# Second block: the product group of each beat ahead of the attention's weight and score tiles

**Trace summary.** How to read it: one execution, slowest core, us unless ns; L and a number is a source line. 1 busy time by engine, 2 the same in 40 slices (tenths; PEclk the granted TensorE clock), 3 DMA queues, 4 the chain that set the end, 5 groups by cost and what they waited for, 6 DMA issues and landing times.

```text
span 2048.9 us, 27877 instructions
## 1 busy us (share of the span) xinstructions
PE 1812.3 (88%) x9472; PEld 1225.5 (60%) x9472; DVE 1175.8 (57%) x3554; ACT 815.8 (40%) x1564; POOL 846.1 (41%) x873
## 2 busy tenths in 40 slices
PE   5898999998989997699888979999898999899987
PEld 3564556565655555477665656666566666666666
DVE  4645565565655532346555647566666767575765
ACT  2434445444444453365444433233333333333322
POOL 1104253433343453245535444544545454444432
PEclk8677999898999898899999989999999999999998
DMA  7515343424335100434544252424242333322223
GB/s 161 109 30 101 65 98 65 101 52 100 65 87 80 62 32 33 167 121 134 137 104 106 73 183 57 105 61 126 69 112 85 99 99 89 92 71 90 83 67 98
DMA packets 122033, 187.87 MB, mean 92 GB/s; under 512 B 16676, under 2 KB 75172, under 8 KB 121892
## 3 DMA queue, kind: packets, MB, share of 16 engines
q1 hardware_dynamic: 117284, 173.50, 34.1%
q0 software_dynamic: 4608, 12.59, 1.7%
HBM read 112.09 MB, written 32.00 MB: 70 GB/s over the span
## 4 chain that ended last, share of the span: by engine, by line
PE 30%; DVE 12%; POOL 7%; ACT 4%; issue 4%; DMA 2%; SPq 1%; ACTq 0%; POOLq 0%; DVEq 0%
PE l_ps L64 16%; PE l_ps L2663 3%; PE l_ps L2493 3%; PE l_ps L2538 2%; PE l_ps L2552 2%; DVE l_hidden L2244 1%; POOL l_rot L1876 1%; DMA s_pieces<-in_f_w_dram 1%; POOL l_h_hl L1943 1%; PE l_ps L2527 1%; DVE l_ps L2035 1%; DVE l_z L1993 1%; POOL s_rows L1937 1%; POOL l_x L1937 1%; PE l_ps L2647 1%
## 5 line engine op out<-in xcount | busy, mean ns | idle before, releaser
L64 PE MATMUL l_ps<-l_fxt,l_f_w 128*128 128x512 f32 x1584 | 443.8, 418 | 10.3 <-DVE l_f_w L1963 4.7
L64 PEld LDWEIGHTS l_ps<-l_fxt,l_f_w 128*128 128x128 f32 x1584 | 302.7, 198 | 89.9 <-issue 13.3
L746 DVE CUSTOM_DVE_ANT_0 l_ps<-l_ps,l_causal 128x128 f32<-128x128 f32 (+3 forms) x512 | 240.0, 513 | 151.4 <-PE l_ps L972 145.5
L1943 POOL TENSOR_TENSOR l_h_hl<-l_hidden,l_h_hl 128x512 fp32r<-128x512 f32 x96 | 131.7, 1373 | 270.0 <-ACT l_h_hl L2403 270.0
L2035 DVE CUSTOM_DVE_ANT_0 l_ps<-l_ps,l_band 128x192 f32<-128x192 f32 (+1 forms) x512 | 163.9, 362 | 129.4 <-PE l_ps L2538 128.4
L985 PE MATMUL l_ps<-l_q_st,l_k_st 50*128 50x128 f32 (+3 forms) x512 | 176.6, 409 | 23.2 <-DVE l_rowmax L746 13.3
L972 PE MATMUL l_ps<-l_k_st,l_q_st 48*128 48x128 f32 (+3 forms) x512 | 172.3, 418 | 18.4 <-issue 10.3
L2343 ACT ACTIVATE l_probs<-l_ps 128x320 f32<-128x320 f32 (+1 forms) x256 | 117.3, 458 | 134.1 <-PE l_ps L2527 69.0
L2663 PE MATMUL l_ps<-l_h_hl,l_f_w 128*128 128x512 f32 x576 | 154.4, 403 | 6.0 <-POOL l_h_hl L1943 6.0
L972 PEld LDWEIGHTS l_ps<-l_k_st,l_q_st 48*128 48x128 f32 x512 | 88.6, 210 | 111.7 <-issue 89.3
L2538 PE MATMUL l_ps<-l_k_st,l_q_st 48*128 48x192 f32 (+1 forms) x512 | 133.2, 314 | 23.9 <-ACT l_probs L2343 10.7
(11 more groups left out here) (233 smaller groups left out, 3390.2 us busy)
## 6 DMA issues: line engine op xcount, KB each, us to landing
l_f_w<-gu_scratch SPq DMA_DIRECT2D x68, 512.0 KB, 3.5
s_pieces<-in_f_w_dram SPq DMA_DIRECT2D x72, 256.0 KB, 4.1
l_f_w<-down_scratch SPq DMA_DIRECT2D x68, 256.0 KB, 3.2
l_q_st<-l_qk SPq DMA_DIRECT2D x96, 128.0 KB, 4.2
l_k_st<-l_qk SPq DMA_DIRECT2D x96, 128.0 KB, 6.4
l_q_st<-l_rot_hl SPq DMA_DIRECT2D x96, 128.0 KB, 4.4
gu_scratch<-l_o_hl SPq DMA_DIRECT2D x12, 512.0 KB, 5.0
s_rows<-in_f_tiles_dram SPq DMA_DIRECT2D x12, 384.0 KB, 5.4
```

The lines of the kernel that those rows point to most:

```text
L64: ins = pe.matmul(out, w[:, i, k, wcols], x[:, j, k, xcols], start=(n == 0), stop=(n == 3 * blocks - 1))
L746: ins = dve.tensor_tensor_reduce(out=tile, in0=tile, in1=causal[:, S - wide:S], scale=1.0, scalar=-3.0e38, op0=ALU.add, op1=ALU.max, accum ...
L1943: pool.tensor_tensor(h_hl[:, r, 1], hidden[:, r], raw(h_hl[:, r, 0]), ALU.subtract).then_inc(h_lo, 1)
```

**Starting point.**

- median of 3 runs: 2047.04 us (2043.72 to 2047.34)
- profiled execution, its own time: 2050.64 us
- its span: 2048.9 us
- TensorE busy: 1812.3 us (88%)
- VectorE busy: 1175.8 us (57%)
- GpSimd busy: 846.1 us (41%)
- ScalarE busy: 815.8 us (40%)
- mean granted TensorE clock: 0.919

**Reference program.**

```python
x = layernorm(x + attn1(x))     # 16 query heads, 4 key/value heads, rotary, |i - j| <= 32
x = layernorm(x + ffn1(x))
# attn1: per head
#   scores = q @ k.T / 4, masked to the band; attn = softmax(scores); ctx = attn @ v; out = ctx @ Wo
# ffn1: shared = (silu(x @ sg.T) * (x @ su.T)) @ sd.T                  # hidden size 512
#       routed = sum over 16 experts of (silu(x @ g_e) * (x @ u_e) * combine_e) @ d_e   # hidden size 64 each
#       combine: sigmoid router, best 2 of 4 groups, top 4 experts, weights normalised
# the last stage of block 0 (ffn0's expert) is computed in "passes" of 512 tokens:
#       relu(x @ w1[e] + b1[e]) @ w2[e] + b2[e]
```

**Change tried.**

`feed` is cut in two. `products`, with the group or groups of the beat, is called first in the beat; `feed` keeps the small work and stays last. The attention part of the beat lies between them.

```diff
                 for b in range(BEATS):
                     t = BEATS * (u - 1) + b - T_BEHIND
                     t = t if 0 <= t <= LAST_T + 3 else None
+                    products(st, u, b, use, steps)
                     weighs, scores = t is not None and t <= LAST_T, u < UNITS
                     if weighs or scores:
                         wt = use() if weighs else None
...
                     if b == 0 and 0 < u <= UNITS:
                         st.maxima(u - 1, use())
                     attention(st, u, n, odd, b, use)
-                    feed(st, u, b, use, steps)
+                    feed(st, u, b, use)
...
-        def feed(st, u, b, use, steps):
+        def products(st, u, b, use, steps):
 
             if u < FFN_BEHIND:
                 for g in range(2 if b % 8 == 7 else 1):
...
                             st.down(m - 1, TILES1 - 1)
                             st.fetch_down(ROUTED * m - 1 + STREAM)
                             st.output(m - 1)
+
+        def feed(st, u, b, use):
+
+
+            if u >= FFN_BEHIND:
+                m, half = divmod(u - FFN_BEHIND, 2)
                 if not half:
                     if b == 0:
                         st.logits_by_lane(m, use())
```

**Forecast.** TensorE, busy 88% of the span, was taken to set the pace. A loss of +7 to +11 us less a gain of 2.0 us and as much again summed to about +5 us, 2052 us; predicted 2051 us, range 2039 to 2064.

**Outcome.** Change in run time: +0.49%.

The changed kernel takes 2055.43 us in the median of 9 runs (2048.25 to 2063.59), against 2047.04 us (2040.46 to 2056.27) of 9 runs of the kernel before on the same chip. The ratio is 1.0049, 95% interval 1.003 to 1.0068: slower by half a per cent, outside of what the runs scatter by. The profiled execution took 2055.43 us, 4.8 us more than the profiled one of before; it shows about half of the median difference. One reason stands in the first 840 us, where the two kernels run the same instructions: the profiled execution of the changed kernel had 190 us at 1.2 GHz there, that of before 203 us.

What follows compares the result with a forecast made beforehand.

Steps and rivals of the forecast that it cites:

- No instruction is added or removed, so the steady part should keep its time.: Steady part: the loop's order of attention tiles and products stays on every engine, products one group ahead, so no time change.
- The cyclic order argument: Loop: the sequence attention tiles, products, attention tiles, products stays what it was on every engine, so the steady part keeps its time.
- priced at +7 to +11 us: Gate product directly behind the turned rows: 13 to 18 us idle in 8 sequences, less 6.4 us of before.
- the 13 to 18 us: TensorE's idle time ahead of the gate product in 8 sequences, about 1.6 us, perhaps 2.2 us, each.
- The gain of 4 us: Tiles no longer queue for a bank behind the turned rows: 2.0 us of waits on z, as much again in smaller ones.
- The other 2 us: Smaller waits of the tiles for a bank, estimated as much again as the 2.0 us of waits on z.
- since VectorE carries the same chain: Combine weights: TensorE's wait of 12.5 us stays, as VectorE's chain has the same work of TensorE beside it.
- the sum: Loss at the gate product less gain at the tiles: about +5 us, 2052 us.
- The rival: New pairing takes half of 22.3 us of GpSimd waits, gate's wait hides in other idle time: 2036 us; no separate chance given.

**Why the prediction was right in direction, and wrong in nearly every term.**

The change made the kernel slower by 0.49% (interval 0.3 to 0.68%), about 10 us. The forecast was 2051 us, 4 us slower, with slower as the likeliest outcome. The main cause of the outcome: the combine weights' group (four small VectorE instructions, then TensorE's turn of the result), moved behind the attention tiles. There GpSimd's subtraction for a hidden tile, and its instruction after that, run beside VectorE's cast and subtraction of the weights and stretch them from 0.20 and 0.22 us to 1.14 and 0.58 us; in six of the eight sequences TensorE's wait for them grows from about 2.0 to 2.8 us or more. From that wait on, TensorE runs 37.5 us at 1.2 GHz in the eight sequences together, against 20.5 us before. Three runs bear it out, each with one edit of the changed kernel. With GpSimd made to wait until the weights are done, and the order on every engine left as it is, the ratio to the kernel before falls from 1.0049 to 0.9947. With the same group one beat later it is 0.9918. With the wait filled by needless products it is 0.9968.

The profiles of all kernels, by what was changed. The two right columns are the time at 1.2 GHz, first the stretches that begin with or just behind the wait for the combine weights, then all from 870 us to the end. Each is one execution; in the first 840 us, where the kernel before and the changed one are the same, their executions differ by 13 us at 1.2 GHz, so small differences of the last column say nothing.

| kernel | ratio | wait for the combine weights, us | low clock behind it, us | low clock from 870 us, us |
|---|---|---|---|---|
| before | 1 | 15.9 | 20.5 | 113 |
| the change | 1.0049 | 20.8 | 37.5 | 126 |
| only the lead of the products | 0.987 | 10.9 | 10.2 | 85 |
| change, turned rows put back | 0.9981 | 20.8 | 23.9 | 92 |
| change, all small work but the turned rows put back | 0.9894 | 10.9 | 3.4 | 75 |
| change, combine group one beat later | 0.9918 | 9.6 | 0 | 66 |
| change, GpSimd kept off the weights | 0.9947 | 13.0 | 13.7 | 96 |
| change, wait filled | 0.9968 | 9.2 | 3.4 | 68 |

*"No instruction is added or removed, so the steady part should keep its time."* Wrong, and the largest miss. The cyclic order argument holds for the products and the tiles, but not for which kind of product meets which tile: the kinds go round in threes and twice a run two groups stand together. With only the lead of one beat kept, the kernel took 2024.47 us, ratio 0.987. Its waits for GpSimd's masked weights fell from 22.3 to 9.0 us, for the combine weights from 15.9 to 10.9 us, for the exponentials from 10.7 to 5.7 us at the score tile, and one sequence in the steady part took 107.2 us at full clock against 112.6 us at 0.97. So the change is a gain of 1.3% and a loss of 1.8%, and the measured 0.5% is what is left of both. Which of these waits gives the 1.3% was not taken apart by runs; the rows name them. In the profiles all of TensorE's waits from 870 us on sum to 101.7 us in place of 115.8, and the 28 us less at 1.2 GHz are worth, as an estimate, half of that, 14 us: the clock and the waits had a like share in the gain.

That the gate product now follows the turned rows at once and waits for them, priced at +7 to +11 us: the mechanism is there. The gate product waits 1.46 us, 8 times, 11.7 us. That is below the 13 to 18 us that I had before the old waits are taken off. Against the 8.0 us of before (6.4 at the score tile and 1.6 at a product) it is +3.7 us. With the turned rows alone put back the ratio fell by 0.68%, from 1.0049 to 0.9981; with the combine group already back, the same move gave 0.24%. The intervals are too wide to say that these two differ, or that the second is more than nothing. In the first of the two the low clock behind the combine weights fell too, from 37.5 to 23.9 us; why it depends on the turned rows, the runs do not say.

The gain of 4 us, from tiles that no longer queue behind the turned rows: the 2.0 us of waits on z at one line are gone, but the wait for the exponentials at the same line grew from 4.1 to 5.2 us. The other 2 us were an estimate, and no row shows them.

That the wait for the combine weights stays, "since VectorE carries the same chain": this is the step that failed and that decided the outcome. The chain does have the same instructions, but in another order, and I looked at VectorE and TensorE only, not at what GpSimd runs beside the chain. 15.9 us became 20.8 us. The Trainium skill, page "GPSIMD Engine Reference", section "Specifications", says that GpSimd's SBUF interfaces are shared with VectorE and that there is contention with VectorE instructions in a 2-port mode or with two SBUF inputs. The trace agrees for the subtraction: it has two SBUF inputs and took 0.58 us beside GpSimd's next instruction. The cast has one input; whether it ran in a 2-port mode no run here shows, but it ended 0.05 us after GpSimd's subtraction, and took 0.20 us where GpSimd was held back.

*The clock had no term in the sum.* In the profiles the waits of the phase differ by 1.8 us only (115.8 and 117.6 us), while the low clock in it grew from 113 to 126 us, and one run of 16 beats with the router takes 2.0 us more, 1.1 of them by the clock. The run that filled the wait shows that the clock falls there for want of work: 1.66 us of products added a sequence, low clock behind the wait 3.4 in place of 37.5 us in the profile, the time down. The Trainium skill, page "TensorE: Matmul & The Clock Gate", section "HAM oscillation — how this bites in real kernels", puts the cost at the time at the low clock times one half. The kernel before agrees: a router run took 51.88 us at 0.97, and 50.41 us where the clock was 1.00, so 1.5 us for about 3.4 us (half: 1.7).

The rival, that half of the 22.3 us of waits on GpSimd's probabilities goes and the time is 2036 us, came true in its first half: 22.3 us became 9.1 us. It was outweighed by the combine group.

That the number came out near is luck: the change is a gain of about 27 us (1.3%) and a loss of about 37 us (1.8%), and the sum had 4 and 9. Of the 1.8%, keeping GpSimd off the combine weights gives back 1.0%, and putting the router, combine and turned output back gives back 1.55%; what the 0.5% between them is was not taken apart.

**What to carry to other kernels.**

- When two groups change places in an in-order program, ask for each short chain that an engine waits on (here four small instructions) what the third engine runs beside it after the move. Here a bulk instruction of GpSimd beside a small VectorE instruction made it nearly six times as long.
- Price a wait of TensorE with the granted clock of the stretch behind it. Here a wait of 2.8 us was followed by 3.4 or 6.8 us at half clock in all six sequences that had it; shortened to about 1.5 us, by 3.4 us in three of six; filled with idle products, by none in those six. Count all sequences before you believe one stretch.
- A change that moves the time by half a per cent can be a gain and a loss, each about three times as large. Split it: here keeping one half of it gives a kernel that is 1.3% faster than before.

**What the runs showed of the hardware.**

- VectorE's 128x64 cast to fp32r took 0.195 us alone and 1.14 us beside a 128x512 GpSimd subtraction, in one and the same kernel (least, median and longest of 8, in ns; six were long):

```profile
L2224 DVE CAST l_combine<-l_combine x8: 195/1136/1140, 1255.9 to 1999.7; 128x64 fp32r<-128x64 f32 x8
```

- The granted clock fell to 1.2 GHz with or just behind short waits. Waits of 1.94 to 1.99 us for the combine weights before the change: a low stretch of 3.4 us behind five of six. Waits of 2.79 to 3.16 us after it: 3.4 us behind two, 6.8 us behind four of six. Waits of 1.50 to 1.86 us with GpSimd held back: 3.4 us behind three of six.
- Needless matmuls can pay: 8 times 1.66 us of them, in a wait, took 0.8% off the changed kernel.
